# Long convolution: VectorE's sum of eleven product slots as four additions of whole slots in place of one reduction

**Trace summary.** The page is one execution under the profiler, slowest core; times in us unless marked ns, Lnnn a source line. Parts: engine busy times, 40 slices in busy tenths (PEclk is TensorE's granted clock), DMA queues, the critical chain, the costliest instruction groups (busy, mean ns, idle before and its releaser), DMA issues. The chain is left out here.

```text
span 1841.0 us, 30904 instructions
## 1 busy us (share of the span) xinstructions
PE 1572.5 (85%) x8720; PEld 1156.0 (63%) x8721; DVE 1230.7 (67%) x2412; ACT 790.3 (43%) x1748; POOL 940.0 (51%) x1103
## 2 busy tenths in 40 slices
PE   4699999999999999999947988989996956899984
PEld 4678877778878778787724555545554956444431
DVE  4688877898777798778738899899897256000000
ACT  3575766676666666666611111111111323322221
POOL 0144444454444444444446877878884005566653
PEclk9799999999999999999979999999998555999997
DMA  4222222222212222212234211211211286344443
GB/s 172 81 83 89 68 83 102 93 94 88 80 67 104 94 94 88 83 65 92 93 127 146 57 43 43 57 36 50 57 43 55 110 281 217 73 75 80 75 75 46
DMA packets 104473, 163.78 MB, mean 89 GB/s; under 512 B 30192, under 2 KB 56816, under 8 KB 104112
## 3 DMA queue, kind: packets, MB, share of 16 engines
q1 hardware_dynamic: 90832, 134.78, 21.8%
q0 software_dynamic: 9376, 19.55, 6.2%
q10 hardware_dynamic: 4160, 8.39, 1.3%
HBM read 125.91 MB, written 35.74 MB: 88 GB/s over the span
## 5 line engine op out<-in xcount | busy, mean ns | idle before, releaser
L1264 PE MATMUL conv_whole<-kv,toep 128*128 128x512 f32 x640 | 351.2, 631 | 47.6 <-DVE prods L1204 47.5
L820 PE MATMUL ring<-xn_hi,win_hi 128*128 128x256 f32 x1088 | 327.0, 301 | 6.1 <-ACT zs L454 3.5
L820 PE MATMUL ring<-xn_lo,win_hi 128*128 128x256 f32 x1088 | 312.8, 288 | 0.0
L820 PE MATMUL ring<-xn_hi,win_lo 128*128 128x256 f32 x1088 | 311.6, 286 | 0.0
L377 POOL TENSOR_TENSOR yz<-ysum,zs 128x256 f32<-128x256 f32 x128 | 119.9, 937 | 311.1 <-DVE ysum L713 311.0
L619 DVE SCALAR_TENSOR_TENSOR xc<-xraw,convw,xc 128x256 f32<-128x256 f32 x384 | 238.9, 687 | 0.0
L820 PEld LDWEIGHTS ring<-xn_hi,win_hi 128*128 128x128 f32 x1088 | 212.2, 195 | 22.4 <-issue 12.3
L1266 PEld LDWEIGHTS conv_half<-kv,toep 128*128 128x128 f32 x640 | 123.6, 193 | 156.6 <-issue 156.6
L820 PEld LDWEIGHTS ring<-xn_lo,win_hi 128*128 128x128 f32 x1088 | 213.2, 196 | 0.8
L820 PEld LDWEIGHTS ring<-xn_hi,win_lo 128*128 128x128 f32 x1088 | 212.1, 195 | 0.0
L487 ACT ACTIVATE mix<-mix,cum_neg 128x256 f32<-128x256 f32 (+1 forms) x512 | 183.9, 442 | 5.7 <-POOL mix L398 5.3
(11 more groups left out here) (250 smaller groups left out, 3382.6 us busy)
## 6 DMA issues: line engine op xcount, KB each, us to landing
mix<-sums SPq DMA_DIRECT2D x64, 768.0 KB, 4.8
xt<-in_x SPq DMA_DIRECT2D x16, 512.0 KB, 3.4
xr<-in_x SPq DMA_DIRECT2D x16, 512.0 KB, 3.5
x<-xr SPq DMA_DIRECT2D x16, 512.0 KB, 2.8
ke<-in_ctx SPq DMA_DIRECT2D x32, 256.0 KB, 3.4
x<-x ACTq DMA_DIRECT2D x4, 2048.0 KB, 20.3
toep<-padded SPq DMA_DIRECT2D x32, 256.0 KB, 3.2
xn<-xn_r SPq DMA_DIRECT2D x32, 256.0 KB, 2.0
```

The source lines that it names most:

```text
L820: mm = nc.tensor.matmul(out, l[a], r[b], start=i == 0, stop=i == len(pairs) - 1)
L1264: nc.tensor.matmul(yw[lb][:], toep[:, u, (lb - mb) * P:(lb - mb + 1) * P], kv[:, u, mb, 0:WB], start=mb == 0, stop=mb == lb)
```

**Starting point.**

- time, median of 3 runs (lowest to highest): 1840.86 us (1840.71 to 1845.55)
- the profiled execution: time, span: 1842.96 us, 1841.0 us
- busy over the span: TensorE, VectorE, GpSimd, ScalarE: 1572.5, 1230.7, 940.0, 790.3 us
- long convolution, from 960 to 1360 us: TensorE, VectorE, GpSimd: 344.89, 362.31, 315.0 us of 400
- granted TensorE clock in its three stretches (960, 1100, 1250 to 1360 us): 0.94, 0.96, 1.00

**Task.**

```python
# x: (16, 256, 512), ctx: (16, 256, 512), head_dim 8, so 32 heads of length 512
x = x + xattn(ctx, ctx, layernorm(x), ssm_kernel, D, 8)

def xattn(k, v, q, ssm_kernel, D, head_dim):       # H = 32 heads h, i and j run over head_dim
    kv = einsum('bhil,bhjl->bijhl', k_, v_)
    y = irfft(rfft(kv, n=2 * L) * rfft(ssm_kernel, n=2 * L), n=2 * L)[..., :L]
    out = y + kv * D[None, None, None, :, None]
    return einsum('bijhl,bhil->bjhl', out, q_)     # the sum over i of convolved products times q
```

**Change tried.** The instruction over strided slots (for each of 128 columns the eleven slots) is replaced by four additions of contiguous slots, each of which waits for the one before: slots 8 to 10 onto 0 to 2, 4 to 7 onto 0 to 3, 2 and 3 onto 0 and 1, and 1 onto 0 into `ot`. They are the additions that GpSimd makes for its two blocks. Three of them count on a new semaphore, `folded`.

```diff
+        folded = sem("folded")
...
                     if lb in DVE_SUMS:
                         dve.wait_ge(prod, PRODS * (KD * h + lb + 1))
                         wait_for(dve, o_turned, h - 1)
-                        nc.vector.tensor_reduce(ot[:, u, lb, :], over(r0, 0, [part_r, [1, GB], [GB, RSUM]]), AX.X,
-                                                ALU.add).then_inc(sum_dve, 1)
+                        r = lambda a, b: prods[:, lb, a * GB:b * GB]
+                        done = (STEPS - 1) * (len(DVE_SUMS) * h + DVE_SUMS.index(lb))
+                        nc.vector.tensor_tensor(r(0, 3), r(0, 3), r(8, 11), ALU.add).then_inc(folded, 1)
+                        dve.wait_ge(folded, done + 1)
+                        nc.vector.tensor_tensor(r(0, 4), r(0, 4), r(4, 8), ALU.add).then_inc(folded, 1)
+                        dve.wait_ge(folded, done + 2)
+                        nc.vector.tensor_tensor(r(0, 2), r(0, 2), r(2, 4), ALU.add).then_inc(folded, 1)
+                        dve.wait_ge(folded, done + 3)
+                        nc.vector.tensor_tensor(ot[:, u, lb, :], r(0, 1), r(1, 2), ALU.add).then_inc(sum_dve, 1)
                         next(following, None)
```

**After the run.** Slower: a run takes 6.0% more time than it did.

The changed kernel takes 1952.34 us (median; 1951.25 to 1952.61), the kernel before 1841.03 us (1840.71 to 1845.55): 1.0597 times as long, 95% interval 1.0579 to 1.0616, or 111.3 us more.

A forecast was written before the change was run, and what follows sets the result against it. VectorE was taken to set the long convolution's pace, busy for 136.92 of 150 us. Chains losing 4.3 us a head, less about 1 us of idle time, times 32 heads gave about 105 us more: 1945 us, range 1885 to 2010.

The forecast's parts named there:

- main cause: In the long convolution, a VectorE instruction on two SBUF operands waits until GpSimd's running one is over; the reduction ran unharmed.
- the forecast's own sum: Per head 4.3 us lost, about 1 us given back by idle time; 3.3 us times 32 heads, about 105 us.
- The additions' own cost: Four additions, 1,280 columns, at about 1.03 ns a column and 0.15 us each: 1.9 us, some 2.1 us with hand-over.
- That the hand-over between dependent additions lets GpSimd in: In the chains of blocks 1 and 3, each hand-over between additions lets GpSimd's next instruction in.
- Size of the waits: Block 1: three waits of 0.5 to 1.27 us, chain about 4 us; block 3: often the 3.44 us build, about 5.5 us.
- That nearly all of VectorE's time reaches the end, and idle time gives 1 us a head back: VectorE's gain or loss per head nearly all reaches the end, 32 times; its idle time returns about 1 us a head.

**Why the prediction was right, and where its steps were not.**

The time came out within the forecast's range (1952 us; 1945 us, 1885 to 2010), and its main cause held, but two of its terms were off and cancelled. That the two numbers lie so close is luck: with the chains as they were measured, the forecast's own sum gives 32 times (2.95 - 1) us = 62 us, or about 1903 us (an estimate).

- **Main cause: right.** The kernel is 111 us slower because VectorE's additions, with both operands in SBUF, wait until a running instruction of GpSimd that reads SBUF is over; GpSimd's grow longer beside them too. With the second operand in PSUM and all else as in the change, the long convolution took 418 us in place of 541 (433 before), and the four additions 2.05 us in place of 3.33 (block 1) and 4.84 (block 3); with GpSimd writing only, 401 us and 2.07 us. The section "Who interferes with whom" of the page "SBUF — State Buffer" of the Trainium skill states this: an instruction of VectorE with two SBUF inputs contends with a GpSimd instruction that reads SBUF, not with one that only writes it, and a reduction never does. All three agree with the runs: the reduction stayed between 2.51 and 2.66 us beside GpSimd's instructions.
- **The additions' own cost: right.** 1.9 us was forecast, 2.1 us with the hand-over from one to the next; 1.95 and 2.05 us were measured. Unhindered they would beat the 2.61 us reduction.
- **That the hand-over between dependent additions lets GpSimd in: the place was wrong.** With additions that did not wait for one another, the chains still took 3.17 and 4.57 us and the long convolution 530 us. The turn went over at an instruction's end, with no semaphore between the additions.
- **Size of the waits: too high.** The forecast had chains of about 4 us for block 1 and 5.5 us for block 3, a head 4.3 us longer; they took 3.33 and 4.84 us, a head 2.95 us longer. For block 1 it put three waits at 0.5 to 1.27 us each; beyond their shortest executions its first three additions took 0.82, 0.35 and 0.12 us on average, and the last was not held up.
- **That nearly all of VectorE's time reaches the end, and idle time gives 1 us a head back: wrong.** With the additions for block 1 alone the kernel lost only 0.3% (1850 us), with those for block 3 alone 5.4% (1944 us), nearly the whole. VectorE's waits for TensorE did not shrink in the changed kernel, they rose from 37.5 to 51.5 us.

The last point is a loop that the forecast had not seen. TensorE may run ahead by blocks 0 and 1 of the next head, 3 of the 10 products of a head, and then stands until VectorE has made the next head's first product, which comes after block 3's chain. Then VectorE needs TensorE's blocks 2 and 3. So a head is the sum of three parts, taken from the starts of VectorE's instructions and averaged over the 31 heads that another follows:

| us a head | before | changed kernel |
|---|---|---|
| block 0's first product to block 3's first product (TensorE's blocks 2 and 3 lie here) | 9.57 | 10.72 |
| block 3's products | 1.50 | 1.61 |
| block 3's sum, to the next head's first product | 2.61 | 4.85 |
| a head | 13.68 | 17.18 |

The 3.50 us more, 31 times, are the 108.5 us. Block 3's chain lies in this loop and brought 2.24 us a head, 69 us. Block 1's chain lies beside the first part, at whose end VectorE waited for TensorE in 26 of the 32 heads before and in 27 after. With the additions for block 1 alone the first part took 9.82 us, hardly more than before.

The first part brought another 1.15 us a head, 36 us, and there TensorE was slower. In one head of the changed kernel (at 1408.10 us), after TensorE had stood 3.35 us, its next two products into `conv_whole` (two records each) took 1.54 and 2.02 us, against 1.08 us later in the same head. Over the long convolution its granted clock, between its levels of 1.2 and 2.4 GHz, fell from a mean of 0.98 to 0.90 of the higher one, and its busy time rose by 43 us. In the run with the additions for block 1 alone (clock 0.97, 391 us busy) and in that with the PSUM operand (0.98, 387 us) the loss of clock was nearly absent, and the first part took 9.82 and 9.58 us; with the additions for block 3 alone (0.90, 423 us) it took 10.60 us. That the clock accounts for these 36 us is read from the traces; it was not tested by itself.

**What to carry to other kernels.**

Before a VectorE instruction is replaced by ones that read two operands from SBUF, look at what GpSimd runs at that time: each of them can wait for a whole GpSimd instruction, and a chain of four can wait four times, as 7 of the 64 chains here did. The records show such a wait as a longer instruction, not as idle time, so compare an instruction's mean with its shortest execution. Where two engines feed each other, find the loop first: here 1.1 us a head more in block 1's sum cost 6 us in all, and 2.2 us more in block 3's about 100.

**What was not expected of the hardware.**

- VectorE loses its turn even between independent additions that follow each other without a wait: where the first three wrote to a tile of their own, the next one's record began 0.08 us before the last ended, and still it stood another 0.58 us until GpSimd's instruction was over.
- GpSimd is slowed as well: GpSimd's addition of 128 columns took 0.456 us on average where VectorE's additions had one operand in PSUM, and 0.614 us in the changed kernel; its busy time rose by 25 us with no instruction more.
- TensorE's products ran at about half speed for a few microseconds after most of its long waits, but not after all: after 3.35 us of standing (at 1408.10 us) one into `conv_whole` took 2.02 us, after 3.34 us (at 1096.42 us of the same execution) the next four took 1.02 to 1.12 us, and in the kernel before one of 2.02 us followed a wait of 2.01 us (at 1096.50 us). One of the next four took over 1.5 us after 27 of the 32 waits for VectorE in the changed kernel, and after 6 of 38 before.
